# One batch's output steps moved ahead on VectorE in the tail, and products of zeros placed in three pauses of TensorE

## The edit

On VectorE, in the tail: the first half of batch 5's output stands directly behind its bias, ahead of the residual sums and norm statistics of batches 6 and 7, instead of behind the first half of the last norm. The bias and output of its second half both stand between the two halves of the last norm; before, the output of the second half stood behind it. The number of instructions on VectorE is the same.

On TensorE: `keep_clock` multiplies the zeroed tile `warm` by itself into a free PSUM bank, 512 columns for each product, and nobody reads the result. Seven stand ahead of the transposition of the row maxima in the first iteration, and three ahead of each of the two ffn projections of batch 7.

```diff
             last_attend(0)
             last_attend(1)
             add_bias(t, 0)
+            output(t, 0)
             late_residual(0, 0)
             late_norm_stats(0, 0)
             late_residual(0, 1)
...
             late_residual(1, 1)
             late_norm_stats(1, 1)
             last_second_norm(0)
-            output(t, 0)
             add_bias(t, 1)
+            output(t, 1)
             last_second_norm(1)
-            output(t, 1)
             late_add_bias(0, 0)
             late_output(0, 0)
             late_add_bias(0, 1)
...
+            def keep_clock(bank, count):
+                for n in range(count):
+                    mm(bank, warm[:, 0:P], warm[:], start=True, stop=True)
...
                 if i == 0:
+                    pe.wait_ge(kv_ready, 2)
+                    keep_clock(rear, 7)
                     negmax_transpose(f)
                     q_project(g, 0)
                 else:
...
             late_u_transpose(1, 0)
+            keep_clock(front, 3)
             late_ffn_project(1, 0)
             late_u_transpose(1, 1)
+            keep_clock(front, 3)
             late_ffn_project(1, 1)
```

## The computation

```python
# x (8, 512, 256) f32, ctx (8, 64, 256) f32, mask (8, 1, 512, 64) int32
def attention(q, k, v, mask):            # keys and values both come from ctx through Wq
    qh, kh, vh = (split_heads(a @ Wq.T + bq) for a in (q, k, v))
    scores = einsum('bhqd,bhkd->bhqk', qh, kh) / sqrt(16)
    scores = where(mask == 0, -1e9, scores)
    o = einsum('bhqk,bhkd->bhqd', softmax(scores), vh)
    return merge_heads(o) @ Wo.T + bo

def ffn(x):                              # quantised to fp8, scaled back, bias added in bf16
    y = dot(fp8(bf16(x) / s_in), fp8(kernel / s_k)) * (s_in * s_k)
    return bf16(y) + bias

x = x + tanh(g_xattn) * attention(layernorm(x), ctx, ctx, mask)
x = x + tanh(g_ffn) * ffn(layernorm(x))
```

## The kernel as it stood

| | us |
|---|---|
| median of 3 runs | 182.53 |
| lowest and highest | 181.32, 183.08 |
| the profiled execution, own time | 181.4 |
| its span in the profile | 179.6 |
| TensorE busy | 160.0 (89%) |
| VectorE busy | 135.9 (76%) |
| ScalarE busy | 128.5 (72%) |
| GpSimd busy | 99.4 (55%) |

### Its profile

One profiled execution on the slowest core, in us unless ns is written; L12 is line 12 of the kernel. 1 busy time (PEld: TensorE's weight loads), 2 busy tenths in 40 slices (PEclk: granted clock), 3 DMA queues, 4 the chain that ended last, 5 costly groups with the idle time before them and its releaser, 6 DMA issues.

```text
span 179.6 us, 3725 instructions
## 1 busy us (share of the span) xinstructions
PE 160.0 (89%) x1207; PEld 90.0 (50%) x1207; DVE 135.9 (76%) x295; ACT 128.5 (72%) x225; POOL 99.4 (55%) x138
## 2 busy tenths in 40 slices
PE   7988799859989999999999999998999889999830
PEld 2535433534456355744583458445853454278510
DVE  3656986977898749994999499549968797467994
ACT  2039799677874799769985998599359946762870
POOL 1566095636477766589547962847186914353600
PEclk9999999999999999999999999999999999999997
DMA  4887980012502240136012601260113311600036
GB/s 141 260 232 230 387 273 6 4 34 43 173 9 46 60 138 11 38 92 227 11 39 77 232 22 35 51 218 7 33 33 124 126 33 40 198 33 4 2 131 219
DMA packets 17971, 18.29 MB, mean 102 GB/s; under 512 B 4512, under 2 KB 14240, under 8 KB 17952
## 3 DMA queue, kind: packets, MB, share of 16 engines
q1 hardware_dynamic: 17952, 18.05, 32.9%
HBM read 11.56 MB, written 4.42 MB: 89 GB/s over the span
## 4 chain that ended last, share of the span: by engine, by line
PE 53%; ACT 17%; DVE 14%; issue 12%; POOL 2%; ACTq 0%; POOLq 0%
PE score L1184 7%; PE front_ps L1125 7%; ACT probs L571 5%; PE den_ps L1243 5%; PE pv_ps L1243 5%; DVE negmax L847 4%; PE score L1182 4%; PE score L1312 3%; ACT u L533 3%; PE rear_ps L1264 3%; ACT u L614 3%; DVE x_all L949 2%; ACT pv L601 2%; PE score L1153 2%; PE score L1187 2%
## 5 line engine op out<-in xcount | busy, mean ns | idle before, releaser
L847 DVE TENSOR_REDUCE negmax<-score 128x16 f32<-128x1024 f32 x32 | 38.0, 1220 | 18.6 <-PE score L1159 18.6
L571 ACT ACTIVATE probs<-score 128x1024 f32<-128x1024 f32 x32 | 30.9, 1018 | 13.3 <-PE score L1187 13.3
L442 POOL TENSOR_TENSOR x_all<-x_all,bo_tg 128x1024 f32<-128x1024 f32 x8 | 19.0, 2370 | 24.3 <-DVE rden_rows L871 24.3
L432 POOL TENSOR_TENSOR att<-rden_wide,pv 128x512 f32<-128x512 f32 x14 | 17.6, 1275 | 7.9 <-DMA rden_wide<-rden_scratch 7.7
L1159 PE MATMUL score<-k_hi,q_hi 64*128 64x256 f32 x128 | 18.5, 370 | 0.0
L1184 PE MATMUL score<-qf,k_pairs 32*128 32x512 f32 x128 | 18.2, 640 | 0.0
L405 POOL TENSOR_SCALAR mbias<-mask_ti 128x512 bf16<-128x512 int32 x8 | 15.8, 1970 | 4.1 <-PE score L1187 3.0
L1202 PE MATMUL pv_ps<-probs,v_ones 64*32 64x512 f32 x112 | 15.2, 601 | 0.5 <-ACT weighed L604 0.5
L1202 PE MATMUL den_ps<-probs,v_ones 64*32 64x512 f32 x112 | 15.2, 601 | 0.0
L842 DVE TENSOR_SCALAR qf<-front_ps,bq 128x512 f32<-128x512 f32 x14 | 10.4, 742 | 6.1 <-PE front_ps L1125 6.1
L1153 PE MATMUL score<-cb,mbias 64*128 64x512 bf16 x64 | 12.5, 384 | 2.7 <-ACT probs L571 1.6
(11 more groups left out here) (180 smaller groups left out, 381.5 us busy)
## 6 DMA issues: line engine op xcount, KB each, us to landing
rden_wide<-rden_scratch SPq DMA_DIRECT2D x14, 256.0 KB
out_dram<-x_all SPq DMA_DIRECT2D x6, 512.0 KB, 3.2
mask_ti<-in_mask_t_dram SPq DMA_DIRECT2D x16, 128.0 KB, 4.3
x_all<-in_x_dram SPq DMA_DIRECT2D x1, 2048.0 KB, 12.5
pv<-weighed SPq DMA_DIRECT2D x56, 32.0 KB, 2.0
x_all<-in_x_dram SPq DMA_DIRECT2D x3, 512.0 KB, 7.7
out_dram<-x_all SPq DMA_DIRECT2D x4, 256.0 KB, 2.1
x_all<-in_x_dram SPq DMA_DIRECT2D x2, 256.0 KB, 2.7
```

The lines of the kernel that those rows point to most:

```text
L432: pool.tensor_tensor(att[:, m], rden_wide[:, m], pv[r % 2][:, m], ALU.mult).then_inc(att_ready, 1)
L442: pool.tensor_tensor(x_all[:, f], x_all[:, f], bo_tg[:].unsqueeze(1).broadcast_to((P, TILES, D)), ALU.add).then_inc(xres_ready, 1)
L571: nc.scalar.activation(probs[:, 2 * g:2 * g + 2], score[g % 2][:, :].rearrange("p (a s) -> p a s", a=2), ACT.Exp, scale=float(DK) ** -0.5) ...
L847: nc.vector.tensor_reduce(negmax[:, n], score[n % 2][:, :].rearrange("p (h j) -> p h j", h=H), AX_X, ALU.max, negate=True).then_inc(max_do ...
```

## Timing with the edit

The kernel now needs 0.64% less time.

| | before | after |
|---|---|---|
| median, us (10 executions each) | 182.12 | 180.87 |
| lowest to highest, us | 181.32 to 185.08 | 180.22 to 181.30 |
| profiled execution, us | 181.4 | 181.28 |
| its span in the profile, us | 179.6 | 179.5 |
| its mean granted TensorE clock | 0.993 | 0.993 |

The ratio of the times is 0.9936, with a 95% interval of 0.9908 to 0.9964: the change makes the kernel 0.4 to 0.9% faster, 1.2 us in the middle. The two profiled executions differ by only 0.1 us, so a comparison of these two traces alone would miss most of it. The spread shrank too, from 1.8 us without the one highest time (181.32 to 183.08) to 1.1 us.

The account below looks back on a forecast made before the run. The prediction took VectorE to set the kernel's end from about 170 us, and TensorE to wait for VectorE's row maxima in the first iteration. 182.53 less 0.55 and a little for the clock gave 181.8 us, range 180.5 to 182.9.

Parts of the forecast that it names:

- a shorter tail: VectorE's dense last stretch: moving one output into an earlier pause starts the last store 0.55 us sooner.
- a little for the clock: TensorE behind the first iteration's pause: if a lower clock slows some executions, the median gains a few tenths more.
- The output moved ahead: VectorE, tail: it fills the 0.64 us pause, making the residual about 0.1 us late, which the second pause takes up.
- The second half of the last norm: VectorE, tail: the output must wait out the bias (0.42 instead of 0.33), so this norm starts 0.1 us later.
- last results: ScalarE, tail: with everything 0.55 us sooner, these are still in time by some 0.5 us.
- The six products of the tail: TensorE, tail: three take 0.7 us in a pause of 0.78, costing nothing at full clock and giving no gain.
- The danger named: First iteration: seven products at low clock take 3.2 us instead of 1.6, never won back: 183.3 us.

## Looking back

### Why the prediction was right, and which of its terms was too small

The change was forecast to take 182.5 us to 181.8, between 180.5 and 182.9, with a chance of 0.81 for within 1%. It took 182.12 to 180.87 us in ten executions each, a ratio of 0.9936 (0.9908 to 0.9964). Direction and range held. The forecast time is 0.9 us above the measured one, and 0.4 of that is the starting point: the three executions that it began from had a median of 182.53 us, the ten had 182.12. The other 0.5 us is a term. The sum held two, a shorter tail and a little for the clock. The first was met; the second was given as "a few tenths", 0.2 us in the sum, and turned out about as large as the first.

**The tail, forecast 0.55 us: measured 0.53.** The argument was that VectorE's stretch to the end is dense, so an instruction taken out of it and put into a pause ahead of it shortens it, minus what the rearranged bias and output cost. From the first residual sum of batch 6 to the end of the last output it was 14.84 us before and 14.85 in three kernels that kept the old order. It was 14.31 twice with the full change, and 14.25 in the two other kernels with the new order. In those two the output put ahead of the first sum held it up by 0.06 us, which the next pause takes up (0.30 us instead of 0.35). From the third sum on, behind that pause, it is 10.95 us before and 10.42 or 10.43 in all four kernels with the new order. The details held too:
- The output moved ahead was expected from 161.63 to 162.38 in the first pause. It ran from 161.72 to 162.47.
- The second half of the last norm was expected to start 0.1 us later, since an output must wait out its bias. From the third residual sum to that norm it was 5.08 us before (166.14 to 171.22) and 5.20 after (166.55 to 171.75).
- ScalarE was expected to have its last results ready some 0.5 us in time. The last two were ready at 174.24 and 175.06, and VectorE took them at 174.64 and 175.77: 0.4 and 0.7 us.

**The seven products of zeros, forecast as a little for the clock: measured 0.5 us in the median, and worth 1.14 us in each execution that they help.** The forecast read from the trace of before that no slow stretch follows the pause of 1.90 us, and that one execution doesn't speak for the others, whose spread of 1.8 us it left as a possible sign. That was the right doubt, but the term got too small a number. The granted clock does fall behind that pause, from full (2.4 GHz) to half (1.2 GHz), only not in every execution. With the reordering alone, the profiled execution has a granted clock of 0.69 from 38 to 40 us and 0.50 from 40 to 42, and the six products of the query projection take 2.66 us instead of 1.66. With only the six products of the tail it is 0.53 and 0.62. TensorE had been busy for 1.10 us (0.92 in the other) of the 3 us from 35 to 38, against 2.54 to 2.61 with the seven products, whose clock stays at 1.00. The loop doesn't absorb it: 1.14 us of the 1.5 lost there still stand at the last group of exponentials. The seven products alone, with VectorE's old order, gave a ratio of 0.9964 (0.9937 to 0.9990), 182.48 to 181.99 us: 0.5 us between the medians, 0.7 by the ratio.

The Trainium skill, on the page "TensorE: Matmul & The Clock Gate", Part 1, says that the clock gate sets the array's rate by how busy it has recently been, and lists half and full as its two states. The traces agree in that the fall to 0.50 comes behind a sparse stretch, and not where zeros fill it; in the trace of before the same stretch brought no fall, so it doesn't decide the matter alone.

How the two make the measured time, as an estimate: 38 of 58 executions of the kernel before had a mean clock of 0.985 or less. If all of them had this fall, the seven products are worth 38/58 of 1.14 us, 0.75 us in the mean (0.69 with the 35 of them that were also longer, 182.31 us or more); with 0.53 of the tail that is 1.2 to 1.3 us. Measured were 1.25 us (182.12 to 180.87) and 1.16 us (182.48 to 181.32) between the medians. So the measured gain has two causes of like size. One is a shorter dense stretch on VectorE, 0.53 us in every trace with the new order. The other is the held clock, 1.14 us in an execution that would have lost it. That it is the seven products that hold it is shown by their gain alone (the ratio of 0.9964), by two traces with the fall against five with the products that lack it, and by the lower mean clock in 2 of 24 executions with the seven and without the six products of the tail, against 38 of 58 before. Its share in the median is not measured so closely, as what stays open shows.

**The six products of the tail, forecast as neutral: neutral.** They ended before the projections behind them were due, and there was nothing to save: in all eight traces, four of them without the six, the granted clock was 1.00 from 160 to 175 us. TensorE's last work ended at 175.17 us in the reordering alone and earlier in the others, at 174.04 in the full change without them. The full change without them has a ratio of 0.9938 (0.9910 to 0.9965), with them 0.9930 (0.9903 to 0.9958). Alone they measured 0.9977 (0.9945 to 1.0009), which holds 1; a gain of two tenths of a per cent can't be excluded by times alone.

**The danger named, that the products themselves run at half clock and end 1.3 us behind the row maxima, was not seen.** In all five traces with them the granted clock was 1.00 and the transposition behind them still waited 0.39 us for VectorE.

What stays open: why the clock falls in some executions and not in others, when the instructions ahead of it are the same and TensorE's pause is 1.90 us in all three traces. And the reordering alone measured a ratio of 0.9945 (0.9912 to 0.9979), median 181.06 us, 1.0 to 1.4 us of gain and more than its 0.53. A part is that the fall seems to have been rarer there: 3 of its 12 executions had both a lower mean clock and a longer time, against 35 of 58 before. By these shares it is worth 0.40 us more, 0.93 in all, near the 1.0 of the ratio. Nothing in the reordering comes ahead of the pause in the first iteration, and why the fall should be rarer is not known; it may be chance. With all the products of zeros added to the reordering the ratio went only from 0.9945 to 0.9930 (0.9938 with the seven alone added, on another chip), and the median not down at all (181.06 to 181.32). So the sum of the two parts fits, but twelve executions of each kernel don't show it.

### What to carry to other kernels

Look for instructions with no haste that stand in a dense last stretch of an engine, and for a pause of the same engine ahead of it that they fit: the gain is about their length less what the rest of the move costs (here 0.66 us less 0.12), and it can be summed from the rows beforehand. Where a kernel's times spread more than those of its relatives, read the granted clock of every execution and not only of the one that was profiled; a sparse stretch of TensorE with dense work behind it may cost the half clock in some executions and not in that one. Products of zeros there are worth trying when they end before the engine is next needed (seven took 1.67 us in a pause of 1.90). Six more ahead of the last short projections, where the clock was at 1.00 without them too, brought nothing that a trace shows.

### What was not expected of the hardware

The same stretch behind the same pause has a granted clock of 1.00 in one execution (before) and 0.50 in another (the reordering alone), with TensorE busy for 1.10 us of the 3 us from 35 to 38 in both. An effect on the time can thus be 0 or 1.14 us in one trace and 0.5 us in a median.

The second thing is the load ahead of the tail that hid the gain in the profiled execution. The reciprocals of batch 6 come back through DRAM, and GpSimd's product `att` waits for them. From the start of the last group of exponentials to the start of the projection that reads `att` it was 7.39 us before, 7.40 with the 13 products, the reordering alone and the full change without the six, 7.48 with the six only, 7.62 with the full change, 7.82 with the seven only and 7.97 with the full change again. In the last of these, where the two engines stood:

```profile
158.43 2.50 POOL L432 TENSOR_TENSOR att<-rden_wide,pv 128x512 f32<-128x512 f32 x2 [3.71 <-DMA rden_wide<-rden_scratch]
160.98 1.59 PEld L1288 LDWEIGHTS front_ps<-wo,att 128*128 128x128 f32 x8 [0.65 <-POOL att L432]
```

Up to 0.58 us of an execution's time hangs on that landing, as much as the whole gain in the tail. What sets it was not tried.
